# Leaving out TensorE's matmuls on constants in the last quarter of a recurrence

### What does this kernel compute?

```python
def reference(x, cond_1024, ...):
    ...
    x = x + _L0_cond_ref(x, cond_1024, ...)     # mixture of experts, token by token
    x = x + _L1_cond_ref(x, cond_1024, ...)     # recurrence over time
    return x

def _L1_cond_ref(x, h0, Wx, Wh, b):
    xW = jnp.einsum('ntd,dh->nth', x, Wx) + b
    def step(prev_h, xw):
        next_h = jnp.tanh(prev_h @ Wh + xw)
        return (next_h, next_h)
    _, h_t = jax.lax.scan(step, h0, swapaxes(xW, 0, 1))
    return swapaxes(h_t, 0, 1)
```

### Which lines change?

The loop over the steps of the recurrence no longer issues the matmuls on constants: none of the 233 is left. `IDLE_STEPS` holds the step numbers in which they were placed: one each in steps 172, 173 and 175 to 180, three in step 174, and three in each of the steps 181 to 254. Everything else is as before, the nine warm-up matmuls on constants at the start of the kernel too.

```diff
                 weights_high(t)
                 for c in range(1, CHUNKS):
                     moe(c, t)
-                for _ in range(IDLE_STEPS.count(t)):
-                    mm(spare[0][:, 0:TOK], ones[:, 0:P], ones[:, :], True)
```

### Where does the old version spend its time?

The page is one execution under the profiler, slowest core; times in us unless marked ns, Lnnn a source line. Parts: engine busy times, 40 slices in busy tenths (PEclk is TensorE's granted clock), DMA queues, the critical chain, the costliest instruction groups (busy, mean ns, idle before and its releaser), DMA issues.

```text
span 240.9 us, 7569 instructions; the slowest of 8 cores (236.0 to 240.9 us)
## 1 busy us (share of the span) xinstructions
PE 229.2 (95%) x3069; PEld 204.9 (85%) x3069; DVE 112.1 (47%) x461; ACT 110.2 (46%) x646; POOL 17.7 (7%) x24
## 2 busy tenths in 40 slices
PE   6589579999999999999999999999999999999996
PEld 4579479999888888888888888888888888888885
DVE  0389986655545444464544445545444223222222
ACT  2477354425455544545555444455544333333332
POOL 2255740000000000000000000000000000000000
PEclk9758955899999999999999999999999999999999
DMA  6993000005400000016000000100000000000001
GB/s 97 317 334 138 4 0 0 1 7 156 194 3 4 1 3 3 3 43 177 4 4 0 3 3 1 46 3 4 0 4 3 0 24 24 3 0 4 3 1 46
DMA packets 5127, 10.04 MB, mean 42 GB/s; under 512 B 818, under 2 KB 2276, under 8 KB 4708
## 3 DMA queue, kind: packets, MB, share of 16 engines
q1 hardware_dynamic: 4948, 9.47, 12.9%
q10 hardware_dynamic: 144, 0.09, 0.3%
HBM read 8.48 MB, written 1.07 MB: 40 GB/s over the span
## 4 chain that ended last, share of the span: by engine, by line
PE 89%; DVE 4%; DMA 4%; issue 1%; SPq 1%; ACT 0%; DVEq 0%
PE rec L394 33%; PE up L394 23%; PE acc L394 17%; PE spare L394 16%; DMA w_raw<-w_in 4%; SPq L347 1%; DVE hit L856 1%; DVE w_lo L809 1%; DVE hit L854 0%; DVE big L879 0%; DVE second L860 0%; DVE comb L867 0%; DVE hs L947 0%; DVE hs_lo L965 0%; ACT w_hi L653 0%
## 5 line engine op out<-in xcount | busy, mean ns | idle before, releaser
L1007 DVE TENSOR_TENSOR state_parts<-h,state_parts 128x8 f16<-128x8 f32 x255 | 42.5, 166 | 108.1 <-ACT h L737 108.1
L737 ACT ACTIVATE h<-rec 128x8 f32<-128x8 f32 x256 | 45.5, 178 | 100.8 <-PE rec L394 100.8
L394 PE MATMUL rec<-state_parts,wh_hi 128*128 128x8 f16 (+1 forms) x1036 | 65.4, 169 | 0.1
L394 PE MATMUL rec<-state_parts,wh_lo 128*128 128x4 f16 x1020 | 64.5, 168 | 0.0
L394 PEld LDWEIGHTS rec<-state_parts,wh_lo 128*128 128x128 f16 x1020 | 42.2, 96 | 20.1
L394 PE MATMUL spare<-ones 128*128 128x256 f32 x233 | 47.2, 307 | 0.0
L728 ACT ACTIVATE state_parts<-rec 128x8 f16<-128x8 f32 x255 | 43.8, 172 | 1.9 <-PE rec L394 1.9
L394 PEld LDWEIGHTS rec<-state_parts,wh_hi 128*128 128x128 f16 x1036 | 42.7, 96 | 0.3 <-issue 0.3
L394 PE MATMUL up<-x_hi,w_hi 128*128 128x256 f32 x128 | 33.5, 324 | 3.4 <-ACT w_hi L653 3.4
L394 PEld LDWEIGHTS spare<-ones 128*128 128x128 f32 x233 | 32.7, 188 | 0.0
L394 PE MATMUL up<-x_lo,w_hi 128*128 128x256 f32 x128 | 32.6, 316 | 0.0
(11 more groups left out here) (103 smaller groups left out, 182.8 us busy)
## 6 DMA issues: line engine op xcount, KB each, us to landing
w_raw<-w_in SPq DMA_DIRECT2D x14, 256.0 KB, 9.0
gate_bc<-scratch SPq DMA_DIRECT2D x3, 1024.0 KB, 7.2
x<-x_in SPq DMA_DIRECT2D x4, 256.0 KB, 8.2
out<-x SPq DMA_DIRECT2D x6, 128.0 KB, 1.9
w_raw<-w_in SPq DMA_DIRECT2D x2, 128.0 KB, 7.0
small<-s_in SPq DMA_DIRECT2D x1, 256.0 KB, 9.6
out<-x SPq DMA_DIRECT2D x2, 112.0 KB, 1.8
small<-s_in ACTq DMA_DIRECT2D x1, 92.0 KB, 5.9
```

What stands on the lines that cost most here:

```text
L394: return pe.matmul(dst, w, v, start=start, stop=stop, skip_group_check=True)
L737: act.activation(h[c % 2][:, :, state_columns(t)], z(t), ACT.Tanh, scale=1.0 / Z_SCALE).then_inc(h_done, 1)
L1007: dve.tensor_tensor(low_part(t), h[(t // STEPS) % 2][:, :, state_columns(t)], high_part(t), ALU.subtract).then_inc(h_lo_done, 1)
```

### How long did it take before?

| | |
|---|---|
| measured time | 242.88 us, median of 3 (242.36 to 243.12) |
| span of the profiled execution, slowest core | 240.9 us (cores 236.0 to 240.9) |
| mean granted TensorE clock of that core | 0.950 |
| TensorE busy (matmul) | 229.2 us, 95% |
| VectorE busy, ScalarE busy | 112.1 us (47%), 110.2 us (46%) |
| matmuls on constants, 128x256 | 233, busy 47.2 us |
| chain that ended last, by line | rec 33%, up 23%, acc 17%, spare (the constants) 16% |

### What did the forecast say?

The prediction took the closed loop of ScalarE, VectorE and TensorE, 0.73 us a step, as the bound; a low clock adds 0.14 and 0.15 us, 0.29 a step, over 68 steps 20 us, giving 262 us, range 249 to 269.

### Did it help?

New time over old: 1.0037, so close to no change.

Without the matmuls on constants the kernel takes 243.84 us (median of 20 runs, 243.42 to 244.34), against 243.01 us before (median of 20 runs on the same chips, 242.01 to 244.16). The ratio is 1.0037, with a 95% interval of 1.0023 to 1.0050: slower, by 0.8 us and not by 19. In some executions the cores of one die show a lower granted clock and take longer; the ratios and their intervals leave those out, so a ratio can differ a little from the quotient of two medians. The clock did fall, for about the last 60 us of every core, and it cost next to nothing.

The account below looks back on a forecast made before the run.

Parts of the forecast that it names:

- nothing is gained at full clock: Recurrence, last quarter: the three constants lie in TensorE's slack, so without them the loop stays at 0.73 us a step.
- the clock falls: TensorE, a few us after step 180: granted clock expected at 0.50, so about 68 of 74 steps run slow.
- the price of the low clock in the loop: Steps at the low clock: 0.29 us more each, about 1.02 us a step; 68 x 0.29 = 20 us.
- the scaling: Small matmul groups at the low clock: times multiplied by 1.58, from 0.63 against 0.40 us for a pair of matmuls.
- The first term: wh_lo group in each slow step: from 0.25 to about 0.40 us, pushing wh_hi back by 0.14 us.
- the second: wh_hi group in each slow step: from 0.26 to about 0.41 us, 0.15 us more.
- half of the 20 us: Slow steps: if something that doesn't scale with the clock holds the small matmuls, half of the 20 us is left.
- The prediction's way to an unchanged time: TensorE after step 180: small matmuls and weight loads keep the clock at 1.00; 242.8 us; within 0.3% had chance 0.09.

### Why was the prediction right on the clock and wrong on its price?

The prediction was 262 us, with a range of 249 to 269; measured were 243.84 us.

**Right: nothing is gained at full clock.** The prediction held that the matmuls on constants lie in the slack of a closed loop from ScalarE's h over VectorE's low part and TensorE's small matmuls to the next h. With the constants left out only from step 181 on, five steps ran bare on one core before the clock fell, and each took 0.726 us, the same as with three constants.

**Right, but too late: the clock falls.** The granted clock went to 0.50, the 1.2 GHz level, on all cores, and stayed there to the end. The prediction put the fall some 4 us after step 181, with no row of this kernel for the 4 us. With everything left out it came earlier on every one of the eight cores, 3.4 to 5.1 us after the h of step 172 and 1.5 to 3.6 us ahead of that of step 181. In steps 172 and 173, and from 175 to 180, the removal had left two wide matmuls of three, and in step 174 none. That the clock would fall there, with wide matmuls of the input product still to come, the prediction missed; 76 to 78 steps ran slow and not 68. When the constants were left out from step 181 on, it fell 1.5 to 4.2 us after the h of step 181.

**Wrong: the price of the low clock in the loop.** The failed step is the scaling. It took the 1.58 of a pair of 256-column matmuls and applied it to the whole busy time of two groups of narrow ones: wh_lo, the four of 4 columns that wait for ScalarE's high part, from 0.25 to 0.40 us, and wh_hi, the four of 8 columns that wait for VectorE's low part, from 0.26 to 0.41 us, together 0.29 us a step. The first term was not there, and the second was a tenth of its size. A longer wh_lo was to push wh_hi back by 0.14 us. But wh_hi starts when VectorE's low part has come, and measured it started 0.434 us after h at either clock. The wh_hi group was to take 0.15 us more. Measured, its four starts spread over 0.102 us where it had been 0.089, and the last one took 2 ns longer. The step went from 0.726 to 0.740 us: 0.014 us, a twentieth of the forecast. 77 x 0.014 is 1.1 us, in place of 20. The prediction did name the true reason, small matmuls held by something that does not scale with the clock, but let it take off only half of the 20 us.

**The cause of the measured outcome.** The loop waits on TensorE only for narrow matmuls, and their pace hardly follows the clock. In a series of fp16 matmuls behind the last step, each with its own 128x128 weights, those of 4 and of 8 columns started 27 ns apart at the low clock and 25 at the full one, while those of 128 columns started 107 ns apart against 56. Of each slow step's 14 ns about 12 lie between the starts of the four wh_hi matmuls and 2 in the duration of the last. Nine of the 12 lie between the first two of the four (48 ns apart against 39); why that distance grows most is not shown. In some 77 steps that is 1.1 us. Another 0.11 us fell on each of the two to five steps a core that ran two 256-column matmuls at the low clock and took 0.85 us. With the constants of steps 172 to 180 put back these steps were gone and the recurrence fell from 187.80 to 187.29 us, against 186.30 before.

The Trainium skill, TensorE: Matmul & The Clock Gate, section Single matmul latency, says that the part of a matmul's latency beside its columns is nearly the same at both levels, about 183 ns cold and 166 ns warm. Here the durations of 8-column matmuls were 168 and 166 ns, with modelled ends, so they too are nearly the same, but the page's difference of 17 ns does not show; the measurement decides. The same page's section Back-to-back issue gap gives small matmuls a start-to-start floor of about 25 ns at the high level that doesn't shrink with the columns. The trace agrees: those of 4 and 8 columns started 25 ns apart there, and 27 ns apart at the low level.

**The two rivals of that cause.** The prediction's way to an unchanged time was that the small matmuls and their weight loads keep the clock up. They don't: even with one 256-column constant a step beside them the clock fell to 0.50. That a gain from the missing constants hides a larger loss fell with the five bare steps of 0.726 us.

**Open.** The recurrence is 1.5 us longer, the kernel's time 0.8 us (0.6 to 1.2 by the interval). In the profiled executions the rest is in the setup ahead of the recurrence, whose end differs from core to core and run to run (first h at 46.8 to 53.4 us over the profiles of before, after and the two kernels with some constants kept). The mean span of all cores, over 20 executions without the constants and 23 of before, grew by 0.97 us, from 238.98 to 239.95, which is also less than 1.5. With the constants kept to step 180 it grew by 0.90 us (12 executions), and the recurrence by 0.99. The setup's instructions are the same in all of them. Whether the earlier start without any constants is chance or has a cause was not tried.

### What carries over to other kernels?

Before a stretch is priced at a lower TensorE clock, look at the width of the matmuls on its critical path: a factor read from 256-column matmuls does not hold for narrow ones, and a loop of 4 and 8 columns paid 2% for half the clock. Fillers that keep the clock up are worth something where wide work follows soon or shares the step, and little where only a serial loop of narrow matmuls is left. The busy time of a group holds the latency of its last matmul, so it does not scale as the distance between starts does. A factor measured on one shape should be checked on the shape that it is applied to, and if no row has it, the forecast should hold both ends: here nothing and 20 us. Look also at what starts each group: the start of wh_hi was VectorE's, and a longer group ahead of it cost nothing while it fitted in that wait.

### What was not expected of the hardware?

- At half the granted clock, fp16 matmuls of 4 and 8 columns, each with its own 128x128 weights, started 27 ns apart against 25 at the full one, those of 64 columns 53 against 29, those of 128 columns 107 against 56. Their durations were 166 and 168 ns against 165 and 166 for the narrow ones, 240 against 192 and 313 against 219 for the wide ones.
- With one 256-column constant a step the profile shows TensorE busy for 5.00 of 5.00 us at a granted clock of 0.50; the busy share did not tell whether the clock held.
- Two 256-column matmuls a step (none in step 174), with the eight small ones, did not hold the clock: on all eight cores it fell 3.4 to 5.1 us after three had become two.
